# Dense attention with values and ones in one stationary tile, its result sorted by 0/1 matrices

## The chip, the cores and the metric

The kernel runs on one core of one Trainium2 chip. The metric is the time of one execution in device microseconds (us). Beside the times of plain runs there is one profiled execution, with its span from the first to the last instruction, and a trace of every engine: PE (matrix products; PEld its weight loads), DVE (vector), ACT (scalar functions), POOL (GpSimd) and SP (which issues DMAs).

## The reference, cut to what matters

Two layers, each an attention over a context and then a mixture of experts, all in fp32, on x of 8 x 256 x 256 (batches, tokens, width). The change is in the first attention, with 16 heads of 16 columns:

```python
qh, kh, vh = proj(layernorm(x), Wq, bq), proj(ctx, Wk, bk), proj(ctx, Wv, bv)   # (8, 16, 256, 16)
score = einsum('bhnd,bhmd->bhnm', qh, kh)
score = where(mask, -1e9, score)
attn = softmax(score, axis=-1)
x = x + einsum('bhnm,bhmd->bhnd', attn, vh).transpose(0, 2, 1, 3).reshape(8, 256, 256) @ Wo.T + bo
...
```

So each head's output is the sum of exp(score) times the values, divided by the sum of exp(score).

## The kernel before

The program has five phases with a barrier after each: setup, dense attention (layer 0), mixture, sparse attention (layer 1), mixture. Both attentions are one function, `attention`, with `sparse` to tell them apart. The dense one works through eight batches i, and in each through 16 steps n, one per head. The order on every engine is written out by hand in one loop per engine (`steps`); engines meet by semaphores alone, and each engine takes its instructions strictly in order. Constants name the step at which a thing is done: `QUERIES`, `KEYS`, `VALUES`, `MAXIMA`, `OUTPUTS`, `LAST_OUTPUTS`, `REST`, `LOW`, `PROJECT`.

Three batches are in work at a time. For batch i + 2 the tokens are normalised (`norm_tokens`, DVE, top of the batch), turned and projected (PE), and queries and keys are split into three bf16 parts: high and middle by ACT casts, the rests by DVE subtractions (`q_rest`, `k_rest`, line 337, in place; `q_low`, `k_low`, line 343). SP stores the parts to DRAM (`store_parts`) and fetches them back stacked by head (`stack`), for the scores of the batch that comes next. For batch i + 1 PE makes the scores with queries as rows (`scores_q`, lines 1036 and 1039, two PSUM banks in turn), some heads at the top of each of steps 0 to 9 as `AHEAD` says (4, 2, 0, 2, 3, 0, 2, 0, 2, 1), and DVE reduces each to its row maxima (`maximum`, line 801), on which PE's next but one head waits. `max_turn` at step 10 needs all 16. For batch i PE makes the scores with keys as rows, shifted by the maxima (`scores_k`, line 1059, two banks), ACT takes the exponential into `pt` (line 719, eight buffers), and POOL multiplies by the mask's 0/1 (line 477).

Four heads make a round r. `outputs` (line 1086) runs when the round's four masks are done: the four heads go to the four 32-column groups of the array, each over two halves of the keys. A pair of rounds shares a PSUM tile: a head has 16 columns, its group 32 rows, so `vz` holds each head's values in one half of 32 columns and zeros in the other, and the odd round accumulates onto the even one. The sums are made likewise, with `den_ones` as stationary tile, eight more matmuls per round. A full-width fp32 matmul and one on a column group both count as two records in the trace. Rounds 0, 1 and 2 come at steps 7, 12 and 15, round 3 at step 3 of the next batch. DVE's `normalise` (reciprocal of the sums, line 819, and product with the values, line 823) follows at steps 13 and, for the second tile, 4 of the next batch; `project_out` (PE) at step 8 needs both, `residual` (DVE) follows at step 9.

## Time and profile before

| what | us |
|---|---|
| three runs | 1028.35, 1027.26, 1023.7 |
| median of the three | 1027.26 |
| profiled execution: time | 1022.73 |
| its span, first to last instruction | 1021.0 |
| loop of the dense attention, first exponential to last residual | 81 to 322 |

The mean clock granted to PE in the profiled execution is 0.896 of 2.4 GHz. In rows of a timeline the first number is the start in us from the span's start and the second the length; in brackets stands how long the engine had been idle before it and what released it. Instructions of one line that follow each other are merged, with their count.

### The profile page before, as it was taken

To read this page: it belongs to the slowest core of one execution; us is meant where nothing else is said; L and a number is where in the kernel's file an instruction comes from. 1 tells how busy PE (TensorE), PEld (TensorE's weight loads), DVE (VectorE), ACT (ScalarE), POOL (GpSimd) and SP (SyncE) were. 2 spreads that over 40 slices of the span, in tenths; PEclk is the share of its full clock that TensorE was granted. 3 is DMA by queue.
4 is the path that set the end of the run, shared out by engine and by line. 5 is a ranking of instruction groups with operands and counts; after the bars stand their busy time and mean duration, and the time that the engine had idled before them with its cause. 6 is when DMAs were issued, how large, how long until landed. Compare 5 with 4: busy or idle time off the path is not lost. (4 is left out here: it accounts for less than half of the span.)

```text
span 1021.0 us, 19967 instructions
## 1 busy us (share of the span) xinstructions
PE 831.7 (81%) x6406; PEld 628.1 (62%) x6407; DVE 645.3 (63%) x1350; ACT 457.2 (45%) x763; POOL 424.6 (42%) x412
## 2 busy tenths in 40 slices
PE   5448999999984869999955899999885639999954
PEld 4326656566542859999832566666553639999941
DVE  5456688887733632222258799999976756656657
ACT  4254434444341344444241666666562225555522
POOL 2104676656783022222121355556453015555522
PEclk9678999999997579999975999999997559999987
DMA  6604445445412201111066555554311202222235
GB/s 170 136 23 124 106 105 143 110 126 116 120 43 69 97 27 42 32 41 32 22 119 170 134 137 131 139 142 137 100 45 53 83 22 68 70 70 72 70 113 169
DMA packets 127715, 95.10 MB, mean 93 GB/s; under 512 B 15994, under 2 KB 120607, under 8 KB 127520
## 3 DMA queue, kind: packets, MB, share of 16 engines
q1 hardware_dynamic: 104976, 58.75, 23.3%
q10 hardware_dynamic: 17104, 20.25, 6.0%
q0 software_dynamic: 5568, 15.25, 5.0%
q8 instruction: 37, 0.61, 0.3%
q14 instruction: 30, 0.25, 0.1%
HBM read 66.88 MB, written 26.50 MB: 91 GB/s over the span
## 5 line engine op out<-in xcount | busy, mean ns | idle before, releaser
L719 ACT ACTIVATE a_pt<-ps 128x512 f32<-128x512 f32 x256 | 144.9, 598 | 162.5 <-PE ps L1059 146.0
L477 POOL TENSOR_TENSOR a_pt<-a_pt,a_counts 128x512 int32<-128x512 int32 x128 | 163.8, 1303 | 120.7 <-ACT a_pt L719 120.0
L801 DVE TENSOR_REDUCE a_m<-ps 128x2 f32<-128x512 f32 (+1 forms) x256 | 164.6, 680 | 53.7 <-PE ps L1039 35.7
L1036 PE MATMUL ps<-a_ks,a_qs 96*128 96x256 bf16 x512 | 115.1, 294 | 46.2 <-DVE a_m L801 21.8
L1839 PE MATMUL ps<-f_xsT,f_w 128*128 128x128 f32 x1232 | 150.8, 279 | 0.0
L1839 PEld LDWEIGHTS ps<-f_xsT,f_w 128*128 128x128 f32 x1232 | 146.2, 196 | 0.1
L1869 PE MATMUL ps<-w,f_hT 128*128 x616 | 142.8, 380 | 2.1 <-DVE f_y L1676 1.3
L1869 PEld LDWEIGHTS ps<-w,f_hT 128*128 128x128 f32 x616 | 112.6, 190 | 15.8 <-issue 2.9
L1649 DVE TENSOR_TENSOR f_hT<-ps,f_b 128x512 f32<-128x512 f32 (+1 forms) x58 | 50.2, 866 | 111.0 <-PE ps L1839 109.9
L830 DVE RECIPROCAL a_sums<-a_sums 128x128 f32<-128x128 f32 x128 | 112.8, 919 | 6.4 <-ACT a_out L606 6.4
L1059 PE MATMUL ps<-a_qs,a_ks 99*128 99x256 bf16 (+1 forms) x512 | 94.9, 277 | 18.3 <-ACT a_pt L719 11.0
L1036 PEld LDWEIGHTS ps<-a_ks,a_qs 96*128 96x128 bf16 x512 | 47.1, 101 | 94.5 <-DVE a_m L801 49.6
L1423 POOL DMA_INDIRECT f_xs<-normed,f_source x58 | 59.3, 1023 | 106.9 <-DVE f_source L1642 83.9
L1487 ACT COPY f_w<-w 128x1024 f32 (+1 forms) x58 | 76.6, 1325 | 26.7 <-issue 16.6
L1498 ACT ACTIVATE f_hT<-f_hT 128x512 f32<-128x512 f32 (+1 forms) x58 | 44.7, 770 | 88.8 <-DVE f_hT L1649 88.8
L1059 PEld LDWEIGHTS ps<-a_qs,a_ks 99*128 99x128 bf16 (+1 forms) x512 | 44.5, 99 | 52.6 <-ACT a_pt L719 22.8
L1086 PE MATMUL ps<-a_pt,a_vz 128*32 128x256 f32 x1024 | 70.9, 396 | 5.3 <-POOL a_pt L477 4.0
L1086 PE MATMUL ps<-a_pt,den_ones 128*32 128x256 f32 x1024 | 69.5, 390 | 0.0
L1039 PE MATMUL ps<-floor,identb 128*128 128x256 bf16 (+1 forms) x256 | 67.2, 291 | 0.0
L1438 POOL DMA_INDIRECT results<-f_y,f_target x39 | 40.1, 1027 | 57.4 <-DVE f_y L1676 57.4
L1438 POOL DMA_INDIRECT results<-y_carried,f_target x19 | 18.7, 986 | 104.3 <-DVE y_carried L1678 104.3
L485 POOL TENSOR_TENSOR a_sums<-a_sums,a_times 128x256 f32<-128x256 f32 x32 | 23.2, 726 | 91.9 <-DVE a_sums L830 91.7
(286 smaller groups left out, 1264.4 us busy)
## 6 DMA issues: line engine op xcount, KB each, us to landing
w<-in_L_ffn_W ACTq DMA_DIRECT2D x32, 512.0 KB, 4.1
parts<-a_parts SPq DMA_DIRECT2D x32, 384.0 KB, 3.0
a_qs<-parts SPq DMA_DIRECT2D x192, 64.0 KB, 2.8
a_ks<-parts SPq DMA_DIRECT2D x168, 64.0 KB, 2.9
normed<-f_xn SPq DMA_DIRECT2D x8, 512.0 KB, 3.3
w<-results SPq DMA_DIRECT2D x10, 256.0 KB, 6.5
ctx<-in_ctx SPq DMA_DIRECT2D x8, 256.0 KB, 3.3
ctx_carried<-in_ctx SPq DMA_DIRECT2D x8, 256.0 KB, 4.2
```

What stands on the lines that cost most here:

```text
L477: nc.gpsimd.tensor_tensor(bits, bits, counts[p][:, :], ALU.mult).then_inc(s["p"], 1)
L719: nc.scalar.activation(pt[:, n % PB, :], ps_st[:, n % 2, :], ACT.Exp).then_inc(s["p" if sparse else "exp"], 1)
L801: nc.vector.tensor_reduce(dst, src, AX.X, ALU.max).then_inc(s["max"], 1)
L830: nc.vector.reciprocal(quarter, quarter).then_inc(s["rec"], 1)
L1036: op = nc.tensor.matmul(ps_s[:, n % 2, t * S:(t + 1) * S], qs[p][0:SROWS, head(n), t * P:(t + 1) * P], ks[p][0:SROWS, head(n), :], start=T ...
L1039: op = nc.tensor.matmul(ps_s[:, n % 2, t * S:(t + 1) * S], c.identb[:, :], c.floor[:, bass.ds(QT * b + t, 1), :].rearrange("p o k -> p (o ...
L1059: op = nc.tensor.matmul(ps_st[:, n % 2, t * S:(t + 1) * S], ks[p][0:KROWS, head(n), t * P:(t + 1) * P], qs[p][0:KROWS, head(n), :], start= ...
L1086: op = nc.tensor.matmul(out, lhs, rhs, start=start, stop=stop, tile_position=(0, 32 * g), skip_group_check=not sparse)
L1423: nc.gpsimd.indirect_dma_start(out=xs[q][:, :], out_offset=None, in_=xn_dram[:, :], in_offset=bass.IndirectOffsetOnAxis(ap=source[:, j:j + ...
L1487: nc.scalar.copy(w1[p][:, :], c.w1[:, bass.ds(e * (KT * F), KT * F)]).then_inc(s["w1"], 1)
L1839: op = nc.tensor.matmul(ps_h[p][:, f * P:(f + 1) * P], w1[p][:, k * F + f * P:k * F + (f + 1) * P], xsT[p][:, k, :], start=k == 0, stop=k ...
L1869: op = nc.tensor.matmul(ps_y, hT[p][:, f, :], c.w2[:, bass.ds(e * (FT * D) + f * D, D)], start=f == 0, stop=f == FT - 1)
```

## The change

Values and sums come from one matmul. `vz` is set to ones and each head's values are written into the first 16 of its 32 columns, so the 32 rows of a column group become 16 of values and 16 of sums. An even round goes to the first 256 columns of the tile, an odd one to the second. The eight matmuls of a round with `den_ones` go; DVE writes the values with two additions a batch, not four.

The result must then be sorted: for each tile ACT copies it to SBUF (`mixed_out`), and PE multiplies it with 0/1 matrices (`pick_rows`, four fp32 matmuls of 128 x 128 by 256) back into the same PSUM tile, values first, sums second, as `normalise` finds them now. The matrices (`spare`) are made once by POOL and they and `mixed` lie in layer 1's weight tile, which is free at that time. The order changes with it: round 1 goes from step 12 to 11, ACT's copies stand in front of the exponentials of steps 12 and 4, PE's `pick_rows` after the scores of step 13 and, at step 4, after the keys; `normalise` moves from step 13 to 14 and from 4 to 5, and `q_low` from 4 to 5, where it follows `normalise` and `k_rest`. The sparse attention keeps what it did.

```diff
--- before.py
+++ after.py
@@ -187,10 +187,8 @@
             nc.vector.memset(c.ones[:, :], 1.0).then_inc(s["ones"], 1)
 
 
-            for n, block_, u, value in ((0, 0, 0, 1), (0, 1, 0, 1), (0, 0, 1, 0), (0, 1, 1, 0),
-                                        (1, 0, 0, 0), (1, 1, 0, 0), (1, 0, 1, 1), (1, 1, 1, 1),
-                                        (2, 0, 0, 1), (2, 1, 0, 0), (2, 0, 1, 0), (2, 1, 1, 1)):
-                nc.vector.memset(c.den_ones[block_ * BLOCK:(block_ + 1) * BLOCK, n, u * DK:(u + 1) * DK], float(value))
+            for block_, u, value in ((0, 0, 1), (1, 0, 0), (0, 1, 0), (1, 1, 1)):
+                nc.vector.memset(c.den_ones[block_ * BLOCK:(block_ + 1) * BLOCK, u * DK:(u + 1) * DK], float(value))
 
             dve.wait_ge(F["mask"], 16)
             nc.vector.tensor_reduce(c.every[:, 0:T0], c.mask8[:, 0:T0, :], AX.X, ALU.min).then_inc(s["every"], 1)
@@ -281,9 +279,12 @@
             out, sums = ([sb(f"{n}{p}", [P, 512], F32) for p in range(2)] for n in ("out", "sums"))
         else:
             rec = sb("rec", [P, S], F32)
+            spare = c.wT[1][:, 0, :, :].rearrange("p k e -> p (k e)")
+            pick = spare.rearrange("p (d o g h e) -> p d o g h e", d=2, o=2, g=4, h=2)
+            mixed = [c.wT[1][:, 1 + n, :, :].rearrange("p k e -> p (k e)") for n in range(2)]
             counts = [sb(f"counts{p}", [P, KT * S], I32) for p in range(2)]
             fall = mp[32:33, 0, :]
-            names += " counts every keep keepdiag floor item_ps item unseen_out bo_step bo_out"
+            names += " pick mixed picked counts every keep keepdiag floor item_ps item unseen_out bo_step bo_out"
             bo_part = c.bo_part
         names += " k_first"
         first_tiles = (0, QT, 2 * QT, 4 * QT, NT)
@@ -306,9 +307,10 @@
 
 
         TURN_X, TURN_C, QUERIES, KEYS, VALUES, MAXIMA = (0, 0, 1, 4, 6, 11) if sparse else (0, 0, 1, 4, 6, 10)
-        OUTPUTS, LAST_OUTPUTS = ((7, 10, 15), 2) if sparse else ((7, 12, 15), 3)
+        OUTPUTS, LAST_OUTPUTS = ((7, 10, 15), 2) if sparse else ((7, 11, 15), 3)
         COUNT = 1
-        REST, LOW = (4, 5), (4, 7)
+        MIXED, PICKED, DIVIDED = (12, 4), (13, 4), (14, 5)
+        REST, LOW = (4, 5), (5, 7)
         PROJECT = (12, 13) if sparse else (8, 8)
         block = st.enter_context(nc.Block())
 
@@ -502,10 +504,16 @@
                                             pattern=[[-1, NBLK], [0, BLOCK]], channel_multiplier=1).then_inc(s["mark"], 1)
             pool.wait_ge(s["mark"], 3 if sparse else 2)
             for p in range(2):
-                nc.gpsimd.memset(vz[p][:, :, :, :], 0.0).then_inc(s["cst"], 1)
+                nc.gpsimd.memset(vz[p][:, :, :, :], float(not sparse)).then_inc(s["cst"], 1)
             if sparse:
                 nc.gpsimd.memset(m[:, :, :], 0.0).then_inc(s["mzero"], 1)
             if not sparse:
+                nc.gpsimd.memset(spare, 0.0).then_inc(s["pick"], 1)
+                pool.wait_ge(s["pick"], 1)
+                halves = c.ident[:, :].rearrange("p (g h e) -> p g h e", g=4, h=2)
+                for den in range(2):
+                    for odd in range(2):
+                        nc.gpsimd.tensor_copy(pick[:, den, odd, :, odd, :], halves[:, :, den, :]).then_inc(s["pick"], 1)
                 pool.wait_ge(s["q_parts"], 1)
                 pool.wait_ge(s["keep"], 2)
                 rest_tiles = NT - 2 * QT
@@ -604,6 +612,13 @@
                     act.wait_ge(s["o"], ROUNDS * b + r - 1)
                 nc.scalar.copy(sums[r % 2][:, :], ps_o[:, 1, :]).then_inc(s["o_out"], 1)
                 nc.scalar.copy(out[r % 2][:, :], ps_o[:, 0, :]).then_inc(s["o_out"], 1)
+
+            def mixed_out(b, tile):
+
+                act.wait_ge(s["o_ps"], ROUNDS * b + 2 * tile + 2)
+                if later(b):
+                    act.wait_ge(s["picked"], OUTS * (b - 1) + tile + 1)
+                nc.scalar.copy(mixed[tile], ps_o[:, tile, :]).then_inc(s["mixed"], 1)
 
             def load_weights(i):
 
@@ -713,6 +728,10 @@
                 act.wait_ge(s["times"], 2)
             for i, p, has_max, has_prep in steps(act):
                 for n in range(H):
+                    if not sparse and n == MIXED[0]:
+                        mixed_out(i, 0)
+                    if not sparse and n == MIXED[1] and later(i):
+                        mixed_out(i - 1, 1)
                     act.wait_ge(s["st_ps"], H * i + n + 1)
                     if later(i) or n >= PB:
                         act.wait_ge(s["o_ps"], ROUNDS * i + n // 4 - 1)
@@ -750,6 +769,8 @@
                     fall_in(i + 2, p)
             if sparse:
                 round_out(B - 1, ROUNDS - 1)
+            else:
+                mixed_out(B - 1, 1)
 
 
         @block.vector
@@ -777,10 +798,8 @@
                     dve.wait_ge(s["o_ps"], ROUNDS * (b - 1))
                 v = M1.rearrange("p (t h d) -> p t h d", t=KT, d=DK)
                 for t in range(KT):
-                    for odd in range(2):
-                        op = nc.vector.tensor_tensor(vz[p][:, t, odd:H:2, odd * DK:(odd + 1) * DK], v[:, t, odd:H:2, :],
-                                                     c.bv[:, :].rearrange("p (h d) -> p h d", d=DK)[:, odd:H:2, :], ALU.add)
-                    op.then_inc(s["v"], 1)
+                    nc.vector.tensor_tensor(vz[p][:, t, :, 0:DK], v[:, t], c.bv[:, :].rearrange("p (h d) -> p h d", d=DK), ALU.add
+                                            ).then_inc(s["v"], 1)
 
             def q_rest(b):
                 rest(nc.vector, b, 0, qf, s["q_hi"], s["q_rest"])
@@ -813,7 +832,7 @@
             def normalise(b, r, p):
 
                 done = OUTS * b + r
-                dve.wait_ge(s["o_ps"], ROUNDS * b + 2 * r + 2)
+                dve.wait_ge(s["picked"], done + 1)
                 if later(b) or r:
                     dve.wait_ge(s["o"], done)
                 nc.vector.reciprocal(rec[:, :], ps_o[:, r, S:2 * S]).then_inc(s["o_step"], 1)
@@ -950,7 +969,7 @@
                             invert(i, n // 4 - 2, n % 4)
                         elif later(i):
                             invert(i - 1, n // 4 + 2, n % 4)
-                    elif n == LAST_OUTPUTS + 1 and later(i):
+                    elif n == DIVIDED[1] and later(i):
                         normalise(i - 1, OUTS - 1, 1 - p)
                     if n == QUERIES + 1 and has_prep and not sparse:
                         q_out(i + 2)
@@ -964,7 +983,7 @@
                         k_low(i + 2)
                     if n == VALUES + 1 and has_max and not sparse:
                         v_out(i + 1, 1 - p)
-                    if n == OUTPUTS[1] + 1 and not sparse:
+                    if n == DIVIDED[0] and not sparse:
                         normalise(i, 0, p)
                     if n == PROJECT[1] + 1 and later(i):
                         residual(i - 1)
@@ -1071,7 +1090,7 @@
                     pe.wait_ge(s["o_out"], 2 * (ROUNDS * b + r))
                 if not sparse and not odd and later(b):
                     pe.wait_ge(s["o"], OUTS * b + tile - 1)
-                for den in range(2):
+                for den in range(1 + sparse):
                     for t in range(KT):
                         for g in range(4):
                             rows = slice(32 * g, 32 * g + 32)
@@ -1079,13 +1098,25 @@
                             if sparse:
                                 out, start, stop = ps_o[rows, den, t * S:(t + 1) * S], True, True
                             else:
-                                out = ps_o[rows, tile, den * S:(den + 1) * S]
-
-                                start, stop = t == 0 and not den and not odd, t == KT - 1 and bool(odd)
-                            lhs = c.den_ones[:, 2 if sparse else odd, :] if den else vz[p][:, t, head(4 * r + g), :]
+                                out = ps_o[rows, tile, odd * S:(odd + 1) * S]
+
+                                start, stop = t == 0, t == KT - 1
+                            lhs = c.den_ones[:, :] if den else vz[p][:, t, head(4 * r + g), :]
                             op = nc.tensor.matmul(out, lhs, rhs, start=start, stop=stop, tile_position=(0, 32 * g),
                                                   skip_group_check=not sparse)
                 op.then_inc(s["o_ps"], 1)
+
+            def pick_rows(b, tile):
+
+                if isinstance(b, int) and b == 0 and tile == 0:
+                    pe.wait_ge(s["pick"], 5)
+                pe.wait_ge(s["mixed"], OUTS * b + tile + 1)
+                for den in range(2):
+                    for odd in range(2):
+                        op = nc.tensor.matmul(ps_o[:, tile, den * S:(den + 1) * S],
+                                              spare[:, (2 * den + odd) * P:(2 * den + odd + 1) * P],
+                                              mixed[tile][:, odd * S:(odd + 1) * S], start=odd == 0, stop=odd == 1)
+                op.then_inc(s["picked"], 1)
 
             def project_out(b, p, t, qf_count):
                 if t == 0:
@@ -1219,12 +1250,18 @@
                         max_turn(i + 1)
                     if n in OUTPUTS:
                         outputs(i, p, OUTPUTS.index(n))
+                    if not sparse and n == PICKED[0]:
+                        pick_rows(i, 0)
+                    if not sparse and n == PICKED[1] and later(i):
+                        pick_rows(i - 1, 1)
                     for t in range(QT):
                         if n == PROJECT[t] and later(i):
                             project_out(i - 1, 1 - p, t, prepared)
                     if n == VALUES and has_max:
                         values(i + 1, 1 - p, prepared)
             outputs(B - 1, 1, ROUNDS - 1)
+            if not sparse:
+                pick_rows(B - 1, 1)
 
             pe.wait_ge(s["y"], B - 1)
             pe.wait_ge(s["qf"], B)
@@ -1933,7 +1970,7 @@
         c.ident = sb("ident", [P, P])
         c.identb, c.bo3 = sb("identb", [P, P], BF16), sb("bo3", [3, D], BF16)
         c.before, c.ones = sb("before", [P, P], BF16), sb("ones", [P, P], BF16)
-        c.den_ones = sb("den_ones", [P, 3, 2 * DK])
+        c.den_ones = sb("den_ones", [P, 2 * DK])
         c.odd = sb("odd", [P, 1])
         c.stat, c.mv = sb("stat", [P, NT, 6]), sb("mv", [P, NT, 2])
         c.w_loaded = [st.enter_context(nc.semaphore(f"w_loaded{l}")) for l in range(2)]
```

## Rows read from the trace of the kernel before

**Rows 1.** Part 1 of the page: busy time, share and instructions by engine

```profile
PE 831.7 (81%) x6406; PEld 628.1 (62%) x6407; DVE 645.3 (63%) x1350; ACT 457.2 (45%) x763; POOL 424.6 (42%) x412
```

**Rows 2.** Timeline of PE: start, length, engine, line, operation [idle before it, releaser]

```profile
165.87 0.38 PE L1047 MATMUL ps<-ident,a_m 128*16 128x128 f32 x2 [0.42 <-DVE a_m L801]
...
166.72 1.07 PE L1086 MATMUL ps<-a_pt,a_vz 128*32 128x256 f32 x16
167.61 1.05 PE L1086 MATMUL ps<-a_pt,den_ones 128*32 128x256 f32 x16
168.59 0.39 PE L1059 MATMUL ps<-a_qs,a_ks 99*128 99x256 bf16 x2
...
174.24 0.28 PE L1036 MATMUL ps<-a_ks,a_qs 96*128 96x256 bf16 x1 [0.89 <-DVE a_m L801]
...
180.73 1.07 PE L1086 MATMUL ps<-a_pt,a_vz 128*32 128x256 f32 x16
181.62 1.05 PE L1086 MATMUL ps<-a_pt,den_ones 128*32 128x256 f32 x16
...
184.68 1.89 PE L1007 MATMUL ps<-a_cT,wT 128*128 128x256 f32 x8
186.41 0.38 PE L1059 MATMUL ps<-a_qs,a_ks 99*128 99x256 bf16 x2
...
196.98 0.39 PE L1047 MATMUL ps<-ident,a_m 128*16 128x128 f32 x2 [0.35 <-DVE a_m L801]
```

**Rows 3.** Timeline of DVE over the same turn

```profile
168.82 1.76 DVE L819 RECIPROCAL a_rec<-ps 128x256 f32<-128x256 f32 x1 [0.85 <-PE ps L1086]
...
170.96 2.62 DVE L761 TENSOR_SCALAR a_xn<-x,mv,rstd 128x256 f32 x2
173.50 2.68 DVE L801 TENSOR_REDUCE a_m<-ps 128x2 f32<-128x512 f32 x4
...
183.25 2.10 DVE L801 TENSOR_REDUCE a_m<-ps 128x2 f32<-128x512 f32 x3 [1.54 <-PE ps L1039]
185.26 1.75 DVE L819 RECIPROCAL a_rec<-ps 128x256 f32<-128x256 f32 x1
...
187.39 0.68 DVE L337 TENSOR_TENSOR a_qf<-a_qf,a_parts 128x512 f32<-128x512 f32 x1
188.82 0.69 DVE L343 TENSOR_TENSOR a_parts<-a_qf,a_parts 128x512 bf16<-128x512 f32 x1 [0.75 <-ACT a_parts L579]
189.43 1.77 DVE L337 TENSOR_TENSOR a_kf<-a_kf,a_parts 128x512 f32<-128x512 f32 x1
...
192.32 1.79 DVE L343 TENSOR_TENSOR a_parts<-a_kf,a_parts 128x512 bf16<-128x512 f32 x1
194.03 0.87 DVE L781 TENSOR_TENSOR a_vz<-ps,bv 128x128 f32<-128x128 f32 x4
194.83 2.10 DVE L801 TENSOR_REDUCE a_m<-ps 128x2 f32<-128x512 f32 x3
```

**Rows 4.** Timelines of ACT (a copy out of PSUM) and POOL (masks)

```profile
10.32 0.59 ACT L175 COPY wT<-ps 128x512 f32<-128x512 f32 x1 [2.37 <-PE ps L223]
...
165.94 8.77 POOL L477 TENSOR_TENSOR a_pt<-a_pt,a_counts 128x512 int32<-128x512 int32 x7 [1.77 <-ACT a_pt L719]
...
285.72 28.38 POOL L477 TENSOR_TENSOR a_pt<-a_pt,a_counts 128x512 int32<-128x512 int32 x23 [1.85 <-ACT a_pt L719]
```

**Rows 5.** Timelines of PE and DVE at the end of the stage

```profile
314.15 1.74 PE L1086 MATMUL ps<-a_pt,a_vz 128*32 128x256 f32 x16 [2.89 <-POOL a_pt L477]
...
317.65 1.76 DVE L819 RECIPROCAL a_rec<-ps 128x256 f32<-128x256 f32 x1 [7.62 <-PE ps L1086]
```

**Rows 6.** Timeline of POOL ahead of the loop

```profile
26.90 2.75 POOL L512 TENSOR_TENSOR w<-ident,keep 128x1536 bf16<-128x1536 f32 x1 [9.01 <-DVE a_parts L343]
```

**Rows 7.** Timeline of PE, and busy time and granted clock (PEclk) in stretches

```profile
99.83 0.39 PE L1036 MATMUL ps<-a_ks,a_qs 96*128 96x256 bf16 x1 [2.27 <-DVE a_m L801]
...
100.00:106.00 6.00, 6.00 (x42) 0.50 0.82 162
```

## The prediction

> **What bounds the kernel now.** Read the page first: PE is busy for 81% of the span [rows 1], but the change touches only the dense attention, about 81 to 322 us, so the question is who paces its loop. Next come the timelines of PE and DVE over one steady turn, from one max_turn (165.87) to the next (196.98): 31.1 us [rows 2]. The turn before it and the two after it are as long to 0.2 us, so one turn stands for five. The reader is to look at the gaps, not at the busy time.
>
> At the top of a batch PE issues the scores of two heads and then sits 0.89 us until DVE has reduced a maximum; the third goes at 174.24 [rows 2]. DVE is late there because of a chain: outputs(1) ends, DVE starts the reciprocal at 168.82, the product follows, then two norm_tokens, and only at 173.50 the maxima [rows 3]. From 174.24 to the outputs at 180.73 PE runs without a gap and paces. From 183.25 DVE has a chain of its own: three maxima, normalise from 185.26, q_rest, a 0.75 us wait for ACT's middle part, q_low, k_rest, two maxima, k_low, v_out, three maxima from 194.83 [rows 3]; PE waits for the last at 196.98 [rows 2]. So PE's full look hides two DVE chains, each with negative slack, and the division of the outputs lies in both.
>
> **The change part by part, PE.** Removed: the eight sums per round, 0.89 us from 166.72 to 167.61, and with the return to the whole array 0.98 (167.61 to 168.59) [rows 2]. Four rounds a batch: 0.98 x 4 = 3.9 us. Added: four full fp32 matmuls per tile. keys is that shape: eight records (two per fp32 matmul), 184.68 to the next instruction at 186.41, 1.73 us; their end comes after 1.89 [rows 2]. Two tiles: 3.5 us. PE is 0.4 us a batch ahead; the sums were cheap, since four column groups ran side by side. That is not where the time moves.
>
> **Tail of a batch, steps 10 to 15.** Outputs(1) goes ahead of one head's scores: it starts at 166.50 in place of 166.72. The last value matmul ends 1.07 later [rows 2], at 167.57. ACT's copy follows after 0.07 and takes 0.59, as the copy of the same shape out of PSUM into wT did [rows 4]: 168.23. Pick starts at 168.30 and ends at 170.19. DVE begins 0.16 after a matmul's end, as now (168.66 to 168.82): 170.35, against 168.82, so normalise is 1.5 us later and ends near 172.5. Behind it on DVE stand norm_tokens and the maxima. The two norm_tokens are paced by POOL: together 2.62 us, while POOL masks seven heads back to back, 8.77 us or 1.25 each [rows 3, 4]. One step of that pace later, the maxima start at 174.75, not 173.50: **+1.25 us a turn**. Bounds: 0 if norm_tokens caught the present slot, 1.6 if it slips past one. I take 1.25. PE comes out of outputs(2) 0.5 us sooner and only waits longer.
>
> ACT's queue: the copy stands in front of exponential 12, which had to wait for the same outputs(1) already, since pt is reused; it ends about as early as now, so nothing is late behind it. At step 4 the copy lies under three heads' scores. Sixteen copies of 0.59 are 9.4 us of ACT time, hidden; without that cover each would cost 0.6.
>
> **Head of a batch, steps 3 to 9** (clock of the old turn, before the 1.25). PE leaves outputs(3) 0.9 us sooner (180.73 + 0.98 = 181.71, not 181.62 + 0.98 = 182.60) [rows 2], so the three maxima start near 182.4. Scores, keys from 183.8, and pick behind keys in PE's order: 185.5 to 187.4. normalise can start at 187.6 instead of 185.26. DVE has only q_rest to put ahead of it, then stands idle for about 2 us. After it: normalise 2.2 (to 189.75), k_rest 1.77, q_low 0.69, two maxima 1.28, k_low 1.79, v_out 0.8, three maxima 2.1 [rows 3]: the last ends near 198.1 against 196.93, **+1.1 us a turn**. v_out has half as many instructions over the same elements; I give it 0.1 us. Bounds: 0 if k_rest and k_low meet no mask (k_rest takes 1.77 where q_rest, the same shape, takes 0.68), +2.2 if q_low meets one as well. Project_out needs that normalise only after 193 and is not late. SP's queue: k_low lands the k parts, which are stored and stacked for the next scores; those transfers move by the same 1.1 to 2.4 us as the turn and PE's third head still waits longer for DVE, so they add nothing.
>
> The Trainium skill, SBUF — State Buffer, section Who interferes with whom, says that DVE and GpSimd share one pair of ports as an exclusive lock, so that the loser waits for the whole instruction. The two durations 1.77 and 0.68 agree with it; by that rule alone a q_low moved behind k_rest could pay a whole mask more.
>
> **Elsewhere.** First batch: no division in its head, and q_low no longer blocks k_rest: -0.6 us (estimate, the 0.69 of one q_low). Batches 6 and 7 prepare nothing; the end is set by POOL's 23 masks in a row from 285.72 [rows 4]; about +0.4. End of the stage, where nothing covers: the last outputs start at 314.15 at half clock and the reciprocal at 317.65 [rows 5]. Now values end at 315.9, copy at 316.55, pick of 1.73 at full clock to 3.5 at half, reciprocal at 318.9 to 320.3: +1.3 to +2.7, taken 1.9. Start: POOL gets one clear and four small copies ahead of its keep matrix, in front of which it sits idle for 9.01 us [rows 6]: nothing, unless they take longer than that, and then only what is over. Eight small DVE memsets less lie behind the mask's load: nothing.
>
> **Sum.** 5 x (1.25 + 1.1) = 11.8; -0.6 + 0.4 + 1.9 = 1.7; together +13.5 us. The profiled execution took 1022.73 us with a span of 1021.0, below two of the three runs shown and 4.5 under their median 1027.26. From it: 1036; from the median: 1041. I forecast **1038 us**. About 0.5% (5 us) is what a measurement of this kernel can tell from no change.
>
> **The rivals.**
>
> (a) *PE paces, and it got lighter* (not slower). If the first maximum does not wait for the division, a turn gives 0.5 us at its tail and 0.2 in its head: 5 x 0.7 = 3.5 off, 1.9 on at the end: 1021 to 1026. It decides where normalise may be 1.5 us late without PE seeing it. Against it: the 0.89 us gap, of its kind one in each of the five turns, means the slack is already negative. For a real gain DVE's chain of the head would have to lose its collisions with POOL too (two of 1.1 us each): 5 x (0.7 + 2.2) = 14.5, about 1012. A gain of that kind has little in the rows. 0.12 for within, 0.08 for faster.
>
> (b) *Only one chain lengthens*: tail 1.25 or head 1.1, the other is absorbed: 5 x 1.2 + 1.7 = 7.7, about 1032. 0.17.
>
> (c) *q_low meets a mask each turn*: 1.1 more, 5 x 1.1 = 5.5: 1043. 0.18.
>
> (d) *PE's clock falls each turn.* PE idles longer at the top of a batch: the present 0.89, the 0.5 it gains and 1.25 make 2.6 to 3 us, broken by the two heads' scores. In this stage a gap of 2.27 us at 99.83 was followed by 1.2 GHz (granted clock 0.50 from 100 to 106) and the gap of 2.89 at 314.15 likewise [rows 5, 7]; gaps near 0.9 were not. Six us at half clock are about 3 us of work lost. Twice in five turns it is +6, each turn +15: 1044 to 1053. 0.13.
>
> The Trainium skill, TensorE: Matmul & The Clock Gate, section HAM oscillation — how this bites in real kernels, has the same mechanism: a wait in every iteration that lets the clock fall each time. The trace agrees that it can happen here, with the 2.27 us [rows 7]; whether these gaps are long enough no row shows.
>
> The forecast itself: 0.32, with its own range of 1032 to 1042.
>
> **Chances and range.** Slower by over 0.5%: forecast, (c), (d) and nearly all of (b): 0.78. Within: 0.14. Faster: 0.08. The range reaches from the same-time case of (a) to (d) with the clock lost in most turns: 1025 to 1051.
>
> **What would show it.** In the changed trace: L1086's matmuls of the dense stage halved, and 64 fp32 matmuls (128 records) for pick, four in about 1.75 us; the steady turn 33 to 34 us instead of 31.1; PE's gap before the third head of a batch near 2 to 3 us, released by a_m; the reciprocal of step 14 released by pick, about 3.7 us after outputs(1) starts (now 2.1); a DVE gap of about 2 us ahead of the reciprocal of step 5; POOL's masks unchanged at 1.25. The prediction is wrong if the turn stays at 31 us: then the division had slack, or POOL's masks moved out of DVE's way; a clock of 0.5 inside the loop would speak for (d); a time under 1020 would mean that PE's own time paced.

## The result, and the profile after

The changed kernel takes **1041.78 us** (median of four runs, 1040.25 to 1042.72) against 1026.31 for the kernel before, measured beside it: 1.0158 times as long, 95% interval 1.0132 to 1.0185. Its profiled span is 1039.7 us (before 1021.0), the mean granted clock 0.88 (0.896).

Part 1 of the page of the changed kernel; it answers to [rows 1]:

```profile
PE 842.2 (81%) x6021; PEld 648.5 (62%) x6023; DVE 635.5 (61%) x1326; ACT 466.2 (45%) x779; POOL 428.2 (41%) x417
```

PE has 385 records less (384 by the program): 32 rounds lost 16 each, and 64 matmuls of the sort came with two each. It is busy 10 us longer all the same, although the products that went and those that came should leave it 0.4 us a batch less: a first hint that the clock has a part in it.

PE over the steady turn from 169.22 to 203.88, which answers to 165.87 to 196.98 in [rows 2]:

```profile
169.22 0.38 PE L1066 MATMUL ps<-ident,a_m 128*16 128x128 f32 x2 [0.42 <-DVE a_m L820]
...
169.75 1.07 PE L1105 MATMUL ps<-a_pt,a_vz 128*32 128x256 f32 x16
...
171.61 2.00 PE L1116 MATMUL ps<-wT 128*128 128x256 f32 x8 [0.24 <-ACT wT L621]
...
178.80 0.28 PE L1055 MATMUL ps<-a_ks,a_qs 96*128 96x256 bf16 x1 [2.76 <-DVE a_m L820]
...
186.86 1.07 PE L1105 MATMUL ps<-a_pt,a_vz 128*32 128x256 f32 x16
...
191.67 1.89 PE L1116 MATMUL ps<-wT 128*128 128x256 f32 x8
...
198.76 0.28 PE L1055 MATMUL ps<-a_ks,a_qs 96*128 96x256 bf16 x1 [0.92 <-DVE a_m L820]
...
203.88 0.39 PE L1066 MATMUL ps<-ident,a_m 128*16 128x128 f32 x2 [0.35 <-DVE a_m L820]
```

The turn is 34.66 us where it was 31.11. Read it in three stretches. From max_turn to the third head 9.58 us where there were 8.37 (174.24 - 165.87): +1.21, and PE's gap is 2.76 instead of 0.89. From the third head to the outputs of round 3: 8.06 where there were 6.49, **+1.57**, though PE does the same work without a gap that DVE makes. From there to the next max_turn: 17.02 for 16.25, +0.77.

DVE over the same turn, which answers to [rows 3]:

```profile
173.64 1.76 DVE L838 RECIPROCAL a_rec<-ps 128x256 f32<-128x256 f32 x1 [2.31 <-PE ps L1116]
...
175.77 2.36 DVE L782 TENSOR_SCALAR a_xn<-x,mv,rstd 128x256 f32 x2
178.06 2.83 DVE L820 TENSOR_REDUCE a_m<-ps 128x2 f32<-128x512 f32 x4
...
193.60 1.76 DVE L838 RECIPROCAL a_rec<-ps 128x256 f32<-128x256 f32 x1 [2.39 <-PE ps L1116]
195.39 0.42 DVE L842 TENSOR_TENSOR a_oT<-ps,a_rec 128x256 f32<-128x256 f32 x1
195.73 0.68 DVE L339 TENSOR_TENSOR a_kf<-a_kf,a_parts 128x512 f32<-128x512 f32 x1
196.33 1.77 DVE L345 TENSOR_TENSOR a_parts<-a_qf,a_parts 128x512 bf16<-128x512 f32 x1
...
199.23 0.67 DVE L345 TENSOR_TENSOR a_parts<-a_kf,a_parts 128x512 bf16<-128x512 f32 x1
...
203.13 0.69 DVE L820 TENSOR_REDUCE a_m<-ps 128x2 f32<-128x512 f32 x1 [1.37 <-PE ps L1058]
```

The reciprocal of step 14 now waits for the sort, that of step 5 behind a gap of 2.39. Of the three subtractions after it only `q_low` is long here (1.77); k_rest and k_low, long before, are short. In the next turn `k_rest` is the long one; it is one a turn in place of two. The last maximum waits 1.37 us for PE: at the end of this turn it is PE that is late.

Where the +1.57 comes from stands in the windows of the changed kernel: stretch in us, its length and PE's busy time, records, granted clock, share of DMA, GB/s. Before, over the same times, each of them reads 1.00:

```profile
108.00:112.00 4.00, 3.62 (x20) 0.57 0.42 119
140.00:144.00 4.00, 1.20 (x6) 0.77 0.98 181
144.00:148.00 4.00, 4.00 (x21) 0.50 0.76 77
180.00:184.00 4.00, 4.00 (x23) 0.61 0.23 66
212.00:216.00 4.00, 2.47 (x13) 0.73 0.77 154
216.00:220.00 4.00, 4.00 (x25) 0.84 0.13 29
248.00:252.00 4.00, 3.84 (x21) 0.57 0.31 78
```

In each of the five turns from the first max_turn (98.18) to the sixth (273.00) the clock falls to its lower level, 1.2 GHz, for some us, at the end of the gap ahead of the third head or right behind it. The five gaps are 2.12, 2.92, 2.76, 2.72 and 2.76 us long.

The end of the stage, PE and DVE, answers to [rows 5]:

```profile
328.23 1.07 PE L1105 MATMUL ps<-a_pt,a_vz 128*32 128x256 f32 x16 [3.20 <-POOL a_pt L479]
330.01 3.62 PE L1116 MATMUL ps<-wT 128*128 128x256 f32 x8 [0.70 <-ACT wT L621]
...
333.66 1.76 DVE L838 RECIPROCAL a_rec<-ps 128x256 f32<-128x256 f32 x1 [7.81 <-PE ps L1116]
```

The whole account, from max_turn to max_turn: the first comes 3.5 us earlier (98.18 for 101.65); the turns are longer by 2.03, 4.79, 3.55, 3.43, 3.31 and 0.42; from the last max_turn to the last residual's statistics it is 1.95 more. Sum +16.0: 338.14 against 322.13. The other 2.7 us of the span lie behind this stage, in code that did not change; over all the profiled runs of this study that part took between 699 and 705 us.

### The profile page after: what moved, and what is told of

Read it like the earlier page. It is cut to its first block and busy times, and to the rows that moved or that the text cites. A ratio compares the mean times of both kernels' runs of the same rounds, so it can differ in the third digit from the quotient of the medians.

```text
span 1039.7 us, 19216 instructions
## 1 busy us (share of the span) xinstructions
PE 842.2 (81%) x6021; PEld 648.5 (62%) x6023; DVE 635.5 (61%) x1326; ACT 466.2 (45%) x779; POOL 428.2 (41%) x417
## 5 line engine op out<-in xcount | busy, mean ns | idle before, releaser
L479 POOL TENSOR_TENSOR a_pt<-a_pt,a_counts 128x512 int32<-128x512 int32 x128 | 166.3, 1323 | 132.5 <-ACT a_pt L738 131.8
L1055 PE MATMUL ps<-a_ks,a_qs 96*128 96x256 bf16 x512 | 118.5, 300 | 58.5 <-DVE a_m L820 34.8
L1460 POOL DMA_INDIRECT f_xs<-normed,f_source x58 | 59.0, 1018 | 107.0 <-DVE f_source L1679 84.0
L1078 PEld LDWEIGHTS ps<-a_qs,a_ks 99*128 99x128 bf16 (+1 forms) x512 | 47.5, 100 | 41.6 <-ACT a_pt L738 13.9
L1058 PE MATMUL ps<-floor,identb 128*128 128x256 bf16 (+1 forms) x256 | 70.4, 301 | 0.0
L838 DVE RECIPROCAL a_rec<-ps 128x256 f32<-128x256 f32 x16 | 28.1, 1758 | 50.0 <-PE ps L1116 50.0
```

What stands on the lines that cost most here:

```text
L479: nc.gpsimd.tensor_tensor(bits, bits, counts[p][:, :], ALU.mult).then_inc(s["p"], 1)
L1055: op = nc.tensor.matmul(ps_s[:, n % 2, t * S:(t + 1) * S], qs[p][0:SROWS, head(n), t * P:(t + 1) * P], ks[p][0:SROWS, head(n), :], start=T ...
L1058: op = nc.tensor.matmul(ps_s[:, n % 2, t * S:(t + 1) * S], c.identb[:, :], c.floor[:, bass.ds(QT * b + t, 1), :].rearrange("p o k -> p (o ...
L1078: op = nc.tensor.matmul(ps_st[:, n % 2, t * S:(t + 1) * S], ks[p][0:KROWS, head(n), t * P:(t + 1) * P], qs[p][0:KROWS, head(n), :], start= ...
L1460: nc.gpsimd.indirect_dma_start(out=xs[q][:, :], out_offset=None, in_=xn_dram[:, :], in_offset=bass.IndirectOffsetOnAxis(ap=source[:, j:j + ...
```

## The experiments

The theory after the result: the sort costs little as work and much as latency, since it stands between outputs and division, and DVE's maxima stand behind the division. Rivals: the work of the sort itself; the lower clock as the cause of most; the places to which `q_low` and the divisions moved. "Stage end" is the start of the last residual's statistics, "turn" the mean of four steady turns, both of the profiled run; each ratio is against runs of the kernel before on the same chip. The rows come from several chips, and the kernel before had medians of 1024.3 to 1026.3 us beside them, so rows are best compared by their ratios, and a difference of medians under about 2 us says nothing. e4, e10 and e11 leave out part of the computation.

| kernel | median us | ratio, 95% | stage end | turn |
|---|---|---|---|---|
| before | 1026.31 | 1 | 322.13 | 31.20 |
| changed | 1041.78 | 1.0158 (1.0132 to 1.0185) | 338.14 | 34.97 |
| e1_late_division | 1024.38 | 1.0001 (0.9984 to 1.0018) | 324.35 | 31.31 |
| e2_before_late | 1022.97 | 0.9989 (0.9968 to 1.0010) | 319.26 | 30.91 |
| e3_filled_gap | 1032.77 | 1.0074 (1.0050 to 1.0098) | 332.65 | 33.27 |
| e4_unsorted | 1010.78 | 0.9861 (0.9819 to 0.9904) | 310.98 | 29.82 |
| e5_late_qlow | 1018.84 | 0.9940 (0.9918 to 0.9962) | 318.55 | 30.08 |
| e6_qlow_early | 1034.14 | 1.0094 (1.0061 to 1.0127) | 332.29 | 33.49 |
| e7_order_alone | 1017.52 | 0.9918 (0.9888 to 0.9948) | 312.41 | 30.38 |
| e8_before_late_qlow | 1024.45 | 0.9991 (0.9972 to 1.0010) | 320.88 | 31.94 |
| e9_order_late_div | 1014.95 | 0.9889 (0.9864 to 0.9914) | 313.70 | 30.04 |
| e10_copies_alone | 1010.58 | 0.9848 (0.9814 to 0.9881) | 307.99 | 28.87 |
| e11_half_sorted | 1038.18 | 1.0119 (1.0095 to 1.0143) | 336.45 | 34.37 |

The same turns cut at the third head's scores and at the outputs of round 3, as above: the tail (from max_turn to the third head), the middle (to the outputs) and the head (to the next max_turn). Means of the four steady turns, in us, from PE's timelines:

| kernel | tail | middle | head |
|---|---|---|---|
| before | 8.41 | 6.49 | 16.29 |
| changed | 9.62 | 8.26 | 17.09 |
| e1_late_division | 7.44 | 6.62 | 17.25 |
| e3_filled_gap | 9.74 | 6.45 | 17.08 |
| e4_unsorted | 7.75 | 7.80 | 14.27 |
| e6_qlow_early | 9.62 | 7.67 | 16.20 |
| e7_order_alone | 7.83 | 6.49 | 16.06 |
| e9_order_late_div | 7.63 | 6.49 | 15.92 |
| e10_copies_alone | 7.52 | 7.16 | 14.19 |
| e11_half_sorted | 8.70 | 7.95 | 17.71 |

The middle is the stretch in which PE paces: 6.3 to 7.1 us in a single turn where the clock stays up, 7.7 to 9.2 where it falls.

### The division of the first tile, moved behind the maxima (e1, e2)

```diff
-        MIXED, PICKED, DIVIDED = (12, 4), (13, 4), (14, 5)
+        MIXED, PICKED, DIVIDED = (12, 4), (13, 4), (1, 5)
...
-                    if n == DIVIDED[0] and not sparse:
-                        normalise(i, 0, p)
+                    if n == DIVIDED[0] and later(i) and not sparse:
+                        normalise(i - 1, 0, 1 - p)
```

> The changed kernel, with the division of a batch's first tile moved on DVE from step 14 to step 1 of the next batch, behind the six maxima there. Copies, pick and everything else stay. If the loss comes from the division standing late in front of norm_tokens and the maxima, and from the clock that falls in the gap this opens, PE's gap before the third head of a batch shrinks below 1 us, the granted clock stays at 1.00 inside the steady loop, the turn goes from 34.4 to 36.1 us back to 31 to 32 us, and the time to 1024 to 1030 us. If copies and pick cost their own time on PE and ACT wherever the division stands, the time stays at 1038 to 1042 us.

> The kernel before, with that one move alone: the first tile's division behind the six maxima of the next batch. If the division already sets PE's gap of 0.89 us at the top of a batch, the gap goes and each of five turns loses 0.5 to 1.2 us: 1020 to 1024 us. If the first maximum is late for another reason (stacked parts landing late, POOL's masks), within 2 us of the kernel before.

The sort stays, with all its work; one division of 2.2 us goes from step 14 to step 1 of the next batch, behind the maxima, and the loss is gone: 1.0001 times the kernel before, where it was 1.0158. DVE's gap ahead of the third head is gone from the steady turns, and the clock stays at 1.00 from 120 to 292 us. In the kernel before the same move removes its 0.89 us gap and gives nothing that can be told from no change; in one turn a wait of 0.57 us for the keys' transfer comes in its place. So it is not the place of the division by itself that was bad; it is bad behind the sort. What the late division does not hide is the sort of the second tile: the head of e1 is as long as that of the changed kernel, and against e9 below, with the same place and no sort, e1 is still 1.1% slower (1.0001 for 0.9889).

### The gap filled with work (e3)

```diff
                         for k in AHEAD[n]:
+                            if not sparse and n == 0 and k == 2 and later(i):
+                                pe.wait_ge(s["qf"], i + 2)
+                                if later(i, 2):
+                                    pe.wait_ge(s["y"], i - 1)
+                                for _ in range(20):
+                                    nc.tensor.matmul(M0[:, 0:S], c.identb[:, :], c.floor[:, 0, :], start=True, stop=True)
                             scores_q(i + 1, 1 - p, k)
```

> The changed kernel with 20 bf16 matmuls of 256 columns, about 2.1 us at full clock, put on PE between the second and the third head's scores at the top of a batch, where PE otherwise waits; they write a bank that nobody reads then. They add work and take no wait away. If the fall of the clock in this gap is a part of the loss, the granted clock stays at 1.00 there, a turn gets 1 to 2 us shorter, and the time is 1032 to 1037 us. If the clock falls without cost, because DVE paces what follows, 1040 to 1043 us or more.

The same chain, the same delay of DVE, but PE runs matmuls in the gap whose result nobody reads. Windows of this kernel over three turns, columns as above:

```profile
140.00:175.00 35.00, 32.84 (x263) 1.00 0.49 120
175.00:210.00 35.00, 31.99 (x252) 1.00 0.37 109
210.00:245.00 35.00, 32.44 (x257) 1.00 0.47 121
```

In the steady turns the clock no longer falls, and the time drops by 9.0 us (1041.78 to 1032.77; 8.6 by the ratios), 1.7 a turn. That is the price of the clock, about 9 of the 15.5 us, although PE does more work here. The stretches agree: the middle is back at 6.45 us, and tail and head are what they were in the changed kernel.

### The sort left out, then put back piece by piece (e4, e10, e11)

e4 leaves out copies and products, e10 the products alone; e11 sorts only the sums:

```diff
             def pick_rows(b, tile):
...
-                for den in range(2):
+                for den in range(1, 2):
```

> The changed kernel without the sorting: no ACT copies and no pick, the division reads the tile as the outputs leave it, at the steps it has in the changed kernel. This leaves out part of the computation. It tells what the removed sums alone are worth. If the division's place in the chain decides, it starts 1 us sooner than in the kernel before, so a steady turn is 29 to 30.5 us and the time 1012 to 1019 us. If the sums are worth only their 3.9 us of PE time a batch where PE paces, and little of it is paced, 1020 to 1025 us.

> The changed kernel with ACT's copies but without the matrix products that sort, so that the division waits for the copy alone (it leaves out the sorting). The delay of each division against the unsorted kernel (1010.8 us) is then the copy's, 0.07 + 0.59 = 0.66 us, of the whole sort's 2.4 to 2.5. If the loss goes with the length of the chain, in proportion: 0.27 of 31 us, 1019 us. If most of it comes only when the gap is long enough for PE's clock to fall in every turn, less: 1011 to 1015, with the clock mostly at full speed.

> The changed kernel with two of the four matrix products of each sort: only the sums are sorted, the values stay as they lie (the sorting of the values is left out). The chain is longer than the unsorted one by 0.66 + 0.9 = 1.55 us per division, of 2.4 to 2.5. In proportion to the chain: 0.63 of 31 us, 1030 us. If most of the loss comes with the clock: 1017 to 1025, with gaps ahead of the third head under 2 us and the clock low in few turns only; the full sort's 1041.8 is then reached in one step.

No cost of the copies can be told (1010.58 after 1010.78, both below what was expected). The first two products of each sort cost 27.6 us; for the other two 3.6 remain, and there the intervals overlap. Neither account of e11 held: the loss is neither in proportion to the chain (1030) nor does it wait for the full length (1017 to 1025). It comes in a step. From the start of outputs(1) to the first tile's reciprocal a steady turn shows 1.51 us in e4, 1.75 in e10, 3.03 in e11 and 3.89 with the full sort: most of the copy's 0.66 us lies under work that DVE does there anyway. In the tail, PE with the copies alone shows what covers the rest:

```profile
188.54 0.88 PE L1076 MATMUL ps<-a_qs,a_ks 99*128 99x256 bf16 x4 [0.66 <-ACT a_pt L736]
...
192.20 0.28 PE L1053 MATMUL ps<-a_ks,a_qs 96*128 96x256 bf16 x1 [1.47 <-DMA a_ks<-parts]
193.62 0.28 PE L1053 MATMUL ps<-a_ks,a_qs 96*128 96x256 bf16 x1 [0.34 <-DVE a_m L818]
```

Here PE waits 0.6 to 1.5 us a turn for the transfer of the keys, ahead of the scores of a batch; DVE's delay lies beside that wait, and at most 0.5 us of it are left one head later. With half the sort the same place reads, in four turns:

```profile
142.56 0.28 PE L1055 MATMUL ps<-a_ks,a_qs 96*128 96x256 bf16 x1 [2.19 <-DVE a_m L820]
...
177.53 0.33 PE L1055 MATMUL ps<-a_ks,a_qs 96*128 96x256 bf16 x1 [2.40 <-DVE a_m L820]
...
211.97 0.40 PE L1055 MATMUL ps<-a_ks,a_qs 96*128 96x256 bf16 x1 [2.60 <-DVE a_m L820]
...
245.08 0.28 PE L1055 MATMUL ps<-a_ks,a_qs 96*128 96x256 bf16 x1 [2.32 <-DVE a_m L820]
```

and the clock falls each turn (0.69 in 142 to 146, 0.62 in 178 to 182, 0.72 in 210 to 214, 0.59 in 246 to 250). The head of a batch pays too. With the copies alone, k_rest and q_low run without a mask:

```profile
207.26 0.69 DVE L339 TENSOR_TENSOR a_kf<-a_kf,a_parts 128x512 f32<-128x512 f32 x1
207.87 0.68 DVE L345 TENSOR_TENSOR a_parts<-a_qf,a_parts 128x512 bf16<-128x512 f32 x1
```

With half the sort DVE first sits idle for 1.61 us ahead of the division, which e10 reaches without a wait, and then both meet one:

```profile
225.73 1.76 DVE L838 RECIPROCAL a_rec<-ps 128x256 f32<-128x256 f32 x1 [1.61 <-PE ps L1116]
...
227.86 1.32 DVE L339 TENSOR_TENSOR a_kf<-a_kf,a_parts 128x512 f32<-128x512 f32 x1
229.10 1.76 DVE L345 TENSOR_TENSOR a_parts<-a_qf,a_parts 128x512 bf16<-128x512 f32 x1
```

The stretches tell how the step of 5.5 us a turn from e10 to e11 splits: 1.2 in the tail, 0.8 in the middle and 3.5 in the head. So most of it lies around the second tile's sort. There PE has the two products (0.9 us) and a wait of 1.64 us for a maximum at step 8, where e10 has none; in two of the four turns (18.5 us, the others 16.9) the clock falls a second time behind that wait (0.58 from 164 to 168 us in one of them). How much of that wait the idle time and how much the two collisions make, no run here tells apart.

A fall of the clock is not by itself what parts the slow kernels from the fast. It falls in three of e4's four steady turns too, and in one of e10's, behind waits for the keys' transfer, and these two are the fastest of all.

### The place of q_low (e5, e6, e8)

`q_low` goes back to step 4, and ACT's cast of the queries' middle part, which it needs, goes ahead of the keys' evacuation: e6 with only that, e5 with e1's division as well, e8 the same on the kernel before.

```diff
-        REST, LOW = (4, 5), (5, 7)
+        REST, LOW = (4, 5), (4, 7)
...
-                    if n == KEYS and has_prep:
-                        k_high(i + 2)
                     if n == QUERIES + 3 and has_prep:
                         middle(i + 2, 0, qf, s["q_rest"], s["q_mid"])
+                    if n == KEYS and has_prep:
+                        k_high(i + 2)
```

> The changed kernel with the division where it put it, and only q_low back at step 4 with ACT's middle cast of the queries in front of the keys' evacuation. It isolates the head's part. If q_low's lock with POOL is a part of the loss, 0.7 to 1.2 us in each of five turns come back and the time is 1034 to 1038 us, with the clock still falling at the top of each batch. If the tail and the clock are the whole loss, 1040 to 1043 us.

> The changed kernel with the first tile's division behind the next batch's first six maxima, and in the head q_low back at step 4, with ACT's middle cast of the queries put in front of the keys' evacuation, so that q_low can run while DVE waits for pick. If in the head q_low's meeting with a mask (1.77 us instead of 0.68) is what makes PE wait 0.9 us for a maximum at step 8, that gap goes and the turn falls from about 31.3 to 30 to 30.7 us: 1017 to 1021 us, below both kernels. If PE paces there anyway (DVE waits 1.37 us for PE ahead of its last maximum), no more than 1 us against the kernel with the late division alone: 1023 to 1026 us.

> The kernel before, sums kept, with the first tile's division behind the next batch's first six maxima and ACT's middle cast of the queries in front of the keys' evacuation, so that q_low waits no more. If DVE's chain in the head sets the turn, the 0.75 us wait goes in five turns and the first batch loses up to 2 us: 1016 to 1020 us. If the stacked parts landing from DRAM hold the top of the batch instead, 1020 to 1024 us.

In the changed kernel it takes 7.6 us off (6.6 by the ratios). The head is 0.9 us shorter, and the clock falls in four of five turns: in the other the gap ahead of the third head, though 2.37 us long, is followed by 1.00. On top of e1 it takes 5.5 off (1018.84). DVE's idle time ahead of the division of step 5 is where `q_low` fits for nothing. On the kernel before it brings nothing, and the trace shows a new wait. PE's values, which go into the bank that the keys leave, now wait for ACT:

```profile
186.69 1.99 PE L1026 MATMUL ps<-wT,a_cT 128*128 128x256 f32 x8 [1.61 <-ACT a_kf L568]
```

There q_rest still stands behind a division, so the cast that needs it is late, and the keys' evacuation queued behind that cast on ACT with it.

### The new order without the sort (e7, e9)

The kernel before, with its sums kept, in the changed order; e9 with e1's move too.

```diff
-        OUTPUTS, LAST_OUTPUTS = ((7, 10, 15), 2) if sparse else ((7, 12, 15), 3)
+        OUTPUTS, LAST_OUTPUTS = ((7, 10, 15), 2) if sparse else ((7, 11, 15), 3)
...
-        REST, LOW = (4, 5), (4, 7)
+        REST, LOW = (4, 5), (5, 7)
...
-                    elif n == LAST_OUTPUTS + 1 and later(i):
+                    elif n == 5 and later(i):
...
-                    if n == OUTPUTS[1] + 1 and not sparse:
+                    if n == 14 and not sparse:
```

> The kernel before with the sums kept and no sorting, but in the order of the changed kernel: second outputs at step 11, divisions at steps 14 and 5, q_low behind k_rest at step 5. If the sort between outputs and division makes the loss, the order alone is within 4 us of the kernel before (1020 to 1028 us), and the first batch is 2 to 3 us shorter, as in the changed kernel, since q_low no longer holds up k_rest there. If the places themselves make it, 1032 us or more.

> The kernel before with its sums kept and no sort, in the changed order (outputs of round 1 at step 11, second division at step 5, q_low at step 5), and with the division of the first tile at step 1 of the next batch. If the division at the top of a batch still costs in this order as it does behind the sort, this is faster than the order alone (1017.5): 1010 to 1015 us. If the division has room there once the sort is away, as the move of the division alone did nothing to the kernel before (0.9989), it is the same: 1016 to 1020.

I had held the order for neutral; e7 is 8 us faster than before, outside the 4 I had allowed. DVE at the head of a batch shows one difference:

```profile
151.18 0.69 DVE L337 TENSOR_TENSOR a_kf<-a_kf,a_parts 128x512 f32<-128x512 f32 x1
151.79 0.68 DVE L343 TENSOR_TENSOR a_parts<-a_qf,a_parts 128x512 bf16<-128x512 f32 x1
...
154.15 1.26 DVE L343 TENSOR_TENSOR a_parts<-a_kf,a_parts 128x512 bf16<-128x512 f32 x1 [0.47 <-ACT a_parts L579]
```

Before, the same three took 1.77, 0.69 and 1.79 [rows 3]: the order alone lets two collisions become half of one. Yet the head gives only 0.23 us a turn. The tail gives 0.58: in the turn from 159.74 the two norm_tokens take 1.73 us, not 2.62, and PE's gap ahead of the third head is 0.34, not 0.89. And about half of the gain, 4.9 of the 9.7 us by which the stage is shorter, lies before the second max_turn: the 2.27 us gap of the first batch and the lower clock behind it [rows 7] become 0.87 us and 1.00. Which of the moved places does this was not run singly. e9 is not told apart from e7 (intervals 0.9864 to 0.9914 and 0.9888 to 0.9948); both beat the kernel before, and have the lowest medians of those that do the whole computation.

Put in a row, the change is: the order 1026 to 1018, the shared matmul to 1011 (e4; the intervals of e7 and e4 overlap a little), the copies nothing, the products to 1042.

## Why the prediction came out as it did

Predicted 1038 us, slower, range 1025 to 1051; measured 1041.78. The direction held, and so did the mechanism, two divisions that the sort makes late on DVE; but the largest single cost, the clock, was left out of the sum. The misses partly cancelled: the five turns from the first to the sixth max_turn lost 17.1 us, not 11.8, and the first batch gave back 3.5, not 0.6. That the number came so near is in part luck, and the time landed in the forecast's own range (1032 to 1042) although rival (d) happened.

- *PE is lighter and does not pace*: held. With the sort's latency gone (e4 against e7) the shared product is worth 6 to 7 us: 1.8 us a turn in the head, of which falls of the clock in e4 take back 1.3; in the changed kernel nothing of that shows.
- *Tail, +1.25 us a turn*: +1.21 (9.58 for 8.37). The reciprocal starts 3.89 us after outputs(1), predicted 3.85. The way there was a little different: the two norm_tokens took 2.36, not 2.62, so they did not keep POOL's pace to the full.
- *Head, +1.1 a turn*: +0.77. The gap ahead of the division is 2.39 (predicted about 2), but one collision with a mask takes the place of two, not two of two: k_rest and k_low meet none, q_low does. The bound "+0 if k_rest and k_low meet no mask" and rival (c) came true together. PE, which lost 0.92 at step 8, sets the end of the turn, not v_out and the last maxima.
- *The clock*: left to rival (d) with 0.13, and it is what happened, in all five turns, with gaps of 2.1 to 2.9 us. Its price was put too high (3 us a fall, +15); it is 1.57 by the stretch behind the third head of the turn shown, and 1.7 a turn by e3. The steady turn came out as 34.4 to 36.1 us, not 33 to 34. The evidence had been in [rows 7]: a gap of 2.27 had let the clock fall, and my own sum made the new gap as long. The step that failed was to hold that open while forecasting the gap itself. A gap's length does not settle it (e6 kept its clock once behind 2.37 us), but with a gap as long as the one on record 0.13 was too low.
- *First batch, -0.6*: -3.5. The loop starts 0.96 us earlier (first exponential 79.88, was 80.84); k_rest, which stood behind a q_low that waited 2.77 us, starts at 91.24, not 93.69, and takes 0.69, not 1.78; and the gap that had pulled down the clock is 1.59 instead of 2.27 us, with 0.73 and 0.85 in the two stretches of 4 us around and behind it instead of 0.50.
- *End of the stage, +1.9*: +1.95, with the products at half clock (3.62 us for four). The lower bound there was added up wrongly: its terms put the reciprocal at 318.5, not 318.9. *POOL's five new instructions* before the loop: 0.66 and 0.76 us, hidden as said, since POOL still stands idle for 7.26 us.
- *The order at no gain*: missed, -8 us by e7. The terms of the sum measured the whole against the turn of before and so took the order's gain with the sort's loss; against e7 the sort, with the sums replaced, costs 24 us.

The Trainium skill, TensorE: Matmul & The Clock Gate, section HAM oscillation — how this bites in real kernels, describes a wait in each iteration that brings the clock down each time, and advises a loop order, or larger operands, by which the engine stays at the higher clock. The changed kernel's trace agrees with the first: five gaps, five falls. No run here tries its remedy; e3 kept the clock up by filling the gap.

The Trainium skill, SBUF — State Buffer, section Who interferes with whom, says that the order of issue decides which of DVE and GpSimd blocks. The runs fit it, though none shows who issued first: in the turns shown the same three subtractions took 4.25 us before, 3.12 in the changed kernel and 2.63 in e7, which differ in DVE's order.

## What to carry to other kernels

Price what is put between a producer and the engine that paces by its latency at that place, and ask what covers it: here a copy of 0.66 us was free under DVE's other work and a transfer's wait, and 0.9 us of products more, twice a batch, cost 27 us. When the sum makes a gap on PE as long as one that already let the clock fall in this trace, the fall belongs in the forecast with a good chance, not in a small rival. A division that nobody needs for ten steps can stand behind the maxima that PE waits for; and an order that comes with a change is worth a run by itself.

## What the runs showed of the hardware

- In the changed kernel a gap of 2.1 to 2.9 us on PE in each of five turns of about 35 us was each time followed by the lower clock, and the stretch behind it took 1.3 to 2.7 us longer than before; 20 small products in the gap kept the higher one (e3).
- The length of one gap does not decide alone whether the clock falls. In e6 a gap of 2.37 us was followed by the higher clock, in e10 one of 0.98 us, 3 us behind one of 0.67, by the lower (for each, a line of PE, then a window that holds or follows it, columns as above; e6 first):

```profile
174.93 0.28 PE L1057 MATMUL ps<-a_ks,a_qs 96*128 96x256 bf16 x1 [2.37 <-DVE a_m L822]
...
170.00:180.00 10.00, 7.32 (x63) 1.00 0.41 109
```

```profile
220.87 0.39 PE L1053 MATMUL ps<-a_ks,a_qs 96*128 96x256 bf16 x1 [0.98 <-DMA a_ks<-parts]
...
222.00:226.00 4.00, 4.00 (x20) 0.50 0.77 156
```

- Going from the four column groups back to the whole array costs about 0.1 us here: the eight value matmuls start at 169.75 and the next scores at 170.75, 1.00 us later, against 0.89 from values to sums [rows 2].
